# Five token tiles for projection to router, transposes two steps behind the scores, the maximum as bias for three of a step's six heads

**Profiler page.** The page is one execution under the profiler, slowest core; times in us unless marked ns, Lnnn a source line. Parts: engine busy times, 40 slices in busy tenths (PEclk is TensorE's granted clock), DMA queues, the critical chain, the costliest instruction groups (busy, mean ns, idle before and its releaser), DMA issues. The chain is left out here.

```text
span 175.8 us, 3428 instructions
## 1 busy us (share of the span) xinstructions
PE 154.2 (88%) x1234; PEld 138.1 (79%) x1234; DVE 116.7 (66%) x278; ACT 92.5 (53%) x192; POOL 96.5 (55%) x100
## 2 busy tenths in 40 slices
PE   6999998998799598599999799789989999999840
PEld 2689797997687486588878698579979999999830
DVE  0399799949869567349684726297576665688642
ACT  3465994372776447217888755433546346333500
POOL 7891196399336895956879791045333334444101
PEclk9999999999999999799999879999999999999995
DMA  5999986200600033020000000000000000000101
GB/s 157 345 320 240 279 221 181 80 0 4 175 6 2 6 89 89 4 80 9 4 0 0 4 2 0 4 0 0 2 4 0 0 0 6 0 0 4 50 0 50
DMA packets 4400, 10.62 MB, mean 60 GB/s; under 512 B 608, under 2 KB 1312, under 8 KB 4384
## 3 DMA queue, kind: packets, MB, share of 16 engines
q1 hardware_dynamic: 4384, 10.41, 20.7%
HBM read 9.96 MB, written 0.44 MB: 59 GB/s over the span
## 5 line engine op out<-in xcount | busy, mean ns | idle before, releaser
L362 POOL TENSOR_TENSOR reg_r<-reg_q,reg_r 128x288 fp32r<-128x288 f32 x22 | 18.2, 828 | 25.8 <-ACT reg_r L572 25.8
L311 POOL TENSOR_TENSOR reg_w<-stage,reg_w 128x768 fp32r<-128x768 f32 x12 | 23.5, 1971 | 7.5 <-ACT reg_w L416 7.5
L572 ACT ACTIVATE reg_r<-reg_q 128x288 fp32r<-128x288 f32 x24 | 10.7, 444 | 29.6 <-DVE reg_q L877 29.6
L340 POOL TENSOR_TENSOR reg_p<-reg_p,rinv 108x648 f32<-108x648 f32 (+1 forms) x12 | 15.0, 1252 | 10.6 <-DVE rinv L781 10.6
L856 DVE TENSOR_SCALAR reg_q<-ps,bup 128x288 f32<-128x288 f32 x24 | 12.4, 517 | 8.7 <-PE ps L1056 8.6
L1220 PE MATMUL ps<-wout,oT 128*108 128x192 f32 (+1 forms) x72 | 15.3, 371 | 1.0 <-DVE w2T L847 1.0
L1052 PE MATMUL ps<-reg_r,reg_w 128*128 128x288 f32 x48 | 15.0, 312 | 0.0
L1220 PEld LDWEIGHTS ps<-wout,oT 128*108 128x108 f32 (+1 forms) x72 | 13.2, 195 | 2.0 <-issue 1.2
L1056 PE MATMUL ps<-reg_r,reg_w 128*128 128x288 f32 x48 | 14.2, 295 | 0.0
L1053 PE MATMUL ps<-reg_r,reg_w 128*128 128x288 f32 x48 | 14.1, 295 | 0.0
L1055 PE MATMUL ps<-reg_r,reg_w 128*128 128x288 f32 x48 | 14.1, 294 | 0.0
(11 more groups left out here) (197 smaller groups left out, 484.8 us busy)
## 6 DMA issues: line engine op xcount, KB each, us to landing
reg_x<-xw_in SPq DMA_DIRECT2D x6, 416.0 KB, 6.2
stage<-w_gu_a SPq DMA_DIRECT2D x4, 384.0 KB, 4.7
stage<-w_gu_b SPq DMA_DIRECT2D x8, 192.0 KB, 3.7
stage<-w_qkv_a SPq DMA_DIRECT2D x3, 384.0 KB, 10.2
stage<-w_qkv_b SPq DMA_DIRECT2D x6, 192.0 KB, 10.1
stage<-w_down SPq DMA_DIRECT2D x3, 384.0 KB, 3.4
wout<-w_out SPq DMA_DIRECT2D x1, 576.0 KB, 12.9
out<-reg_q SPq DMA_DIRECT2D x6, 72.0 KB, 1.7
```

What stands on the lines that cost most here:

```text
L311: nc.gpsimd.tensor_tensor(dst[:, 1, :], raw, f(dst[:, 0, :]), ALU.subtract).then_inc(s_wlop, 1)
L340: nc.gpsimd.tensor_tensor(pp, pp, rinv[0:n, u % 2, :].unsqueeze(2).to_broadcast([n, 6, n]), ALU.mult).then_inc(s_p, 1)
L362: nc.gpsimd.tensor_tensor(acts[:, n % NACT, 1], act_f[:, n % 4], f(acts[:, n % NACT, 0]), ALU.subtract).then_inc(s_alo, 1)
```

**Old kernel.**

- median of three runs: 178.46 us (177.28 to 178.48)
- the profiled execution's own time: 177.54 us
- its span in the profile: 175.8 us
- TensorE busy: 154.2 us, 88%
- TensorE, weight loads: 138.1 us, 79%
- VectorE busy: 116.7 us, 66%
- GpSimd busy: 96.5 us, 55%
- ScalarE busy: 92.5 us, 53%
- mean granted clock of TensorE: 0.967

**Computes.**

```python
h = einsum('bnd,de->bne', patchify(x), W) + b               # 16 x 36 tokens, 768 -> 192
q, k, v = heads(h @ w_qkv.T)
q = q * rsqrt(norm(q, axis=1) + 1e-8)                       # norm over the heads
k = k * rsqrt(norm(k, axis=1) + 1e-8)
p = softmax(einsum('bhid,bhjd->bhij', q, k) / scale[:, None, None])
h = layernorm(h + merge(einsum('bhij,bhjd->bhid', p, v)) @ w_out.T + b_out)
logits = h @ Wr + br
vals, idx = top_k(logits, 2)
w = softmax(vals)
gu = minimum(h @ Wgu + bgu, 7.0)                            # all 8 experts
gate, up = gu[..., :192], maximum(gu[..., 192:], -7.0)
down = ((up + 1) * gate * sigmoid(1.702 * gate)) @ Wd + bd
h = layernorm(h + sum(take(down, idx) * w))
```

**Modification.** Projection, LayerNorm, transposition and router run on tiles of 108, 108, 108, 124 and 128 tokens, while attention keeps its six; the outputs of attention for the last two of these tiles are kept in the keys' half of the buffer of queries and keys. Transposes run on the probabilities of k-2 and the product with V on those of k-3, with a third buffer of probabilities. The maximum comes out negated; heads 0 to 2 of a step take it as the bias of an exponential each, heads 3 to 5 by one matmul and one exponential. The router's weights are transposed into one bank for tiles 0 to 2 and one for tiles 3 and 4, and taken out in two batches instead of six. Ahead of attention, ScalarE copies V of tiles 0 to 2 (VectorE copied 0 to 3, now 3 and 4), VectorE adds two of GpSimd's squares, a Sqrt on one column stands ahead of the first root, and GpSimd's parts of pieces 6 and 7 of the weights wait for the norms of the first tile. Two later weight pieces, 15 and 16, are converted behind the loop.

```diff
+TSIZES = [GRP, GRP, GRP, 124, 128]
+TOFFS = [0, GRP, 2 * GRP, 3 * GRP, 3 * GRP + 124]
+LATE = 3
+NE = HB + 1
...
+        Pr2 = sb("Pr2", [128, 6 * GRP])
...
+        def probabilities(u):
+
+            return (Pr[:, 0], Pr[:, 1], Pr2)[u % 3]
+
+        def o_tiles(g):
+
+            if g < LATE:
+                return oT[:, g % 2, :, 0:SIZES[g]]
+            o = OFFS[g] - OFFS[LATE]
+            return qk[:, NP:2 * NP, o:o + SIZES[g]]
+
+        W_BATCH = [(0, 1, 2), (3, 4)]
...
 # ScalarE, ahead of attention
+            nc.scalar.activation(warm[:, :], sm[:, C_SCALE:C_SCALE + 1], ACT.Sqrt)
             act.wait_ge(s_const, 1)
+            root(0)
             square(10)
-            root(0)
             square(11)
             first_root(0)
+            v_evac(0)
+            v_evac(1)
             root(1)
             first_root(1)
+            v_evac(2)
...
             def exps(u):
                 n = SIZES[u // 2]
+                act.wait_ge(s_mx, u + 1)
+                if u >= 3:
+                    act.wait_ge(s_pt, u - 2)
+                b = s_bank(u)
+                for h in range(HB):
+                    nc.scalar.activation(probabilities(u)[0:n, h * n:(h + 1) * n], ps[0:n, b, h * n:(h + 1) * n],
+                                         ACT.Exp, bias=f(mx_r[0:n, u % 2, h:h + 1])).then_inc(s_e, 1)
                 act.wait_ge(s_sub, u + 1)
-                if u >= 2:
-                    act.wait_ge(s_pt, u - 1)
-                b = s_bank(u)
-                nc.scalar.activation(Pr[0:n, u % 2, 0:6 * n].rearrange("p (b n) -> p b n", b=2),
-                                     ps[0:n, b:b + 2, 0:HB * n], ACT.Exp).then_inc(s_e, 1)
+                nc.scalar.activation(probabilities(u)[0:n, HB * n:6 * n], ps[0:n, b + 1, 0:HB * n], ACT.Exp)\
+                    .then_inc(s_e, 1)
...
             for k in range(0, NU):
                 exps(k)
-                if k in (9, 11):
-                    w2_hi(k // 2 - 4)
-                if k >= 2:
-                    o_evac(k - 2)
-                if k >= 1:
-                    pt_evac(k - 1)
-                if k >= 5 and k % 2 == 1:
-                    h1_evac(k // 2 - 2)
-                if k >= 7 and k % 2 == 1:
-                    choose(k // 2 - 3)
+                if k == 10:
+                    h1_evac(2)
+                if k >= 3:
+                    o_evac(k - 3)
+                if k >= 2:
+                    pt_evac(k - 2)
+                if k in (6, 8):
+                    h1_evac(k // 2 - 3)
+                if k in (8, 11):
+                    choose((k - 8) // 3)
                 if k in (0, 2, 4):
                     w_hi(8 + k // 2)
-                if k >= 6:
+                if 6 <= k < 10:
                     w_hi(k + 5)
...
 # VectorE
             def row_max(u):
                 if u >= 2:
-                    dve.wait_ge(s_sub, u - 1)
+                    dve.wait_ge(s_e, NE * (u - 1))
...
-                                     X).then_inc(s_mx, 1)
+                                     X, negate=True).then_inc(s_mx, 1)
...
 # GpSimd, ahead of attention
+            pool.wait_ge(s_qn, 1)
             w_lo(6)
+            pool.wait_ge(s_kn0, 1)
             w_lo(7)
...
 # TensorE
             def subtract_max(u):
                 pe.wait_ge(s_mx, u + 1)
-                for i in range(2):
-                    last = mm(ps[0:n, b + i, 0:HB * n], minus_r[0:n, 0:n],
-                              mx_r[0:n, u % 2, HB * i:HB * i + HB].unsqueeze(2).to_broadcast([n, HB, n]),
-                              start=False, stop=True, skip_group_check=True)
-                last.then_inc(s_sub, 1)
+                mm(ps[0:n, b + 1, 0:HB * n], ident_r[0:n, 0:n],
+                   mx_r[0:n, u % 2, HB:2 * HB].unsqueeze(2).to_broadcast([n, HB, n]),
+                   start=False, stop=True, skip_group_check=True).then_inc(s_sub, 1)
...
                     scores(k + 1)
                 if k == 0:
                     v_proj(5)
-                if k in (9, 11):
-                    w_transpose(k // 2 - 4)
+                if k == 10:
+                    h1_transpose(2)
+                if k == 11:
+                    logits(2)
+                    gate_up(0)
+                if k >= 3:
+                    weighted(k - 3)
                 if k >= 2:
-                    weighted(k - 2)
-                if k >= 1:
-                    p_transpose(k - 1)
-                if k >= 6 and k % 2 == 0:
+                    p_transpose(k - 2)
+                if k in (6, 8):
+                    h1_transpose(k // 2 - 3)
+                if k in (4, 6, 8):
+                    project(k // 2 - 2)
+                if k in (7, 9):
                     logits(k // 2 - 3)
-                if k >= 5 and k % 2 == 1:
-                    h1_transpose(k // 2 - 2)
-                if k >= 3 and k % 2 == 1:
-                    project(k // 2 - 1)
+            gate_up(1)
+            weighted(9)
+            p_transpose(10)
+            project(3)
             weighted(10)
             p_transpose(11)
-            gate_up(0)
-            logits(3)
-            gate_up(1)
+            gate_up(2)
             weighted(11)
-            h1_transpose(4)
-            gate_up(2)
-            w_transpose(2)
-            project(5)
+            h1_transpose(3)
+            w_transpose(0)
+            gate_up(3)
             spread(0)
...
+            project(4)
             spread(2)
...
+            h1_transpose(4)
             gate_up(6)
...
+            logits(3)
+            logits(4)
             gate_up(8)
```

More of the change, by code:

```diff
@@ L103, in vit_layer @@
         mask_rf = rnorm[:, 1, 0:HB * GRP]
-        h1 = sb("h1", [128, 2, D + DB])
+        reg_h = sb("reg_h", [128, 2 * (D + DB)])
+        h1 = reg_h[:, :].rearrange("p (a n) -> p a n", a=2)
+        filler = reg_h[:, 0:BANK // 2].bitcast(bf16)
         w2T = sb("w2T", [128, T], f32r)
@@ L150, in two, with o_stationary @@
             return ap.rearrange("p (a n) -> p a n", a=2)
+        def probabilities(u):
[5 more added lines that the diff above has]
+            return qk[:, NP:2 * NP, o:o + SIZES[g]]
+        def o_stationary(i, m):
+            if i < LATE:
+                return oT[:, i % 2, m, 0:TSIZES[i]]
+            o = TOFFS[i] - TOFFS[LATE]
+            return qk[:, NP + m, o:o + TSIZES[i]]
+        W_BATCH = [(0, 1, 2), (3, 4)]
         s_x = [sem(f"s_x{i}") for i in range(NC)]
@@ L224, in s_bank, with lg_col, wt_bank @@
             return 2 * (u % 2)
-        O_BANK, W_COL = 6, HB * GRP
-        L_BANK, HT_COL, LG_COL = 7, 0, W_COL + GRP
+        O_BANK = 6
+        L_BANK, HT_COL, LG_COL = 7, 0, 480
         ACC = 4
         B_BANK = O_BANK
+        def lg_col(g):
+            return LG_COL + 8 * (g == NTT - 1)
         def ht_bank(g):
-            return O_BANK if g < 4 else L_BANK
-        def wt_bank(g):
-            return O_BANK if g == 2 else L_BANK
+            return O_BANK if g < 2 else L_BANK
+        def wt_bank(b):
+            return (O_BANK, L_BANK)[b]
         def place(n):
@@ L321, in _ @@
                 w_lo(k)
-            for m in range(7, 12):
+            for m in range(7, 10):
                 add_square(m)
@@ L338, in probs @@
                 pool.wait_ge(s_rinv, u + 1)
-                pp = Pr[0:n, u % 2, 0:6 * n].rearrange("p (h j) -> p h j", h=6)
+                pp = probabilities(u)[0:n, 0:6 * n].rearrange("p (h j) -> p h j", h=6)
                 nc.gpsimd.tensor_tensor(pp, pp, rinv[0:n, u % 2, :].unsqueeze(2).to_broadcast([n, 6, n]),
@@ L368, in _ @@
             for k in range(0, NU):
-                if k >= 4 and k % 2 == 0:
-                    root(k // 2 - 2, SIZES[k // 2 - 2], s_ve, s_rstd)
+                if k in (5, 7, 9):
+                    root(k // 2 - 2, TSIZES[k // 2 - 2], s_ve, s_rstd)
                 probs(k)
@@ L373, in _ @@
                     k_norm(2 + k // 2)
-                if k >= 6 and k % 2 == 0:
+                if k >= 7 and k % 2 == 1:
                     gap_exp(k // 2 - 3)
@@ L377, in _ @@
                     w_lo(8 + k // 2)
-                if k >= 7:
+                if 7 <= k < 11:
                     w_lo(k + 4)
+            root(3, TSIZES[3], s_ve, s_rstd)
+            w_lo(15)
+            act_lo(0)
             w_lo(16)
[L381 to L384, removed]
             act_lo(1)
             act_lo(2)
+            root(4, TSIZES[4], s_ve, s_rstd)
             act_lo(3)
-            gap_exp(4)
             act_lo(4)
             act_lo(5)
-            gap_exp(5)
-            for n in range(6, LAST_LO):
+            act_lo(6)
+            gap_exp(3)
+            gap_exp(4)
+            for n in range(7, LAST_LO):
                 act_lo(n)
@@ L595, in _ @@
                 exps(k)
-                if k in (9, 11):
-                    w2_hi(k // 2 - 4)
+                if k == 10:
+                    h1_evac(2)
+                if k >= 3:
+                    o_evac(k - 3)
                 if k >= 2:
-                    o_evac(k - 2)
```

(112 more changed lines are left out.)

166 lines of the change are left out of this document (74 added, 92 removed).

**Estimate beforehand.** The prediction took TensorE to have no slack in attention and to bound the expert stretch. Savings of 11 us on TensorE, less 5.5 us for ScalarE and GpSimd, gave 178.5 - 11 + 5.5 = about 173 us, range 168.5 to 177.

**After the run.** Faster: a run takes 6.4% less time than it did.

The changed kernel takes 0.9363 of the time before (95% interval 0.9296 to 0.943), 11.4 us less of 178.47 us. That is more than the predicted 5.5 us by a factor of two. Beside the experiments, in another group of runs, the ratio was 0.9395 (0.9311 to 0.9478).

A forecast was written before the change was run, and what follows sets the result against it.

The forecast's parts named there:

- The waits for the scaled probabilities and the slow projections behind them: Attention on TensorE: transposes one step later remove 3.5 of 5.5 us waits and 2 of 2.6 us lost by two projections.
- The maximum's matmul: Attention steps on TensorE: one of two maximum matmuls goes; two span 0.51 us, so twelve steps save about 3 us.
- the charge for ScalarE: Attention steps: split exponentials take 1.23 us against 0.70, 6.3 us over twelve; ScalarE paces late steps, charged 4 us.
- Five tiles: TensorE: five token tiles for six save one projection, a pair of transposes and a set of logits, about 2.5 us.
- GpSimd hides 1.5 us in the early steps: Early attention steps: GpSimd's own work, about 3 us a step, hides another 1.5 us of the gain.
- The clock: TensorE in attention: its clock fell after the 2.5 us wait, granted 0.83 on average from 70 to 80 us, slowing the projection.

**Why the prediction had the right side and half the size.**

The kernel was forecast 5.5 us faster and became 11.4 us faster, 0.9363 of its time before. The main cause is two things that add up. Five token tiles for six with a new late schedule, together with the work moved ahead of attention, are worth about 6.5 us: with VectorE's old order and the early transposes put back, and only these and the bias new, the kernel took 0.9636 of the time before (0.9555 to 0.9716). With the maximum taken as before too, its fastest run was 169.91 us, against a median of 177.31 us of the old kernel. The rest, 4.9 us, came with the order of VectorE's work and the late transposes, and the order was what counted: making the sum of the exponentials before the LayerNorm, and nothing else, took the old kernel to 0.9782 of its time, 3.9 us less.

Two steps of the prediction failed. Its mechanism had the late transposes take TensorE's waits away; the runs put VectorE's order in their place. Its sum gave the five tiles 2.5 us and the work ahead of attention nothing; together they were worth about 6.5 us, and these 4 us are the larger part of the 5.9 us by which the forecast missed. Step by step:

- **The waits for the scaled probabilities and the slow projections behind them, -5.5 us: size near, cause wrong.** The prediction put them down to the transposes standing one step behind the scores. With the transposes put back there, all else as changed, the kernel took 0.9307 of the time before, no slower than the changed kernel, and the long wait stayed away. The cause was VectorE: it made the LayerNorm of a finished tile ahead of the sum, and so GpSimd's scaling started late and ran beside a VectorE operation, 2.51 us for 1.27. With both the transposes and the order taken back the wait returned (2.20 us, the projection behind it 3.51 us) and the ratio rose to 0.9636. The wait was read up to GpSimd, its last releaser, and not one engine further. The order was worth 3.9 us on the old kernel and about 5.8 us on the new one with early transposes; that the size came out near 5.5 us is luck. Whether late transposes alone would have hidden the wait was not run.
- **The maximum's matmul, -3 us, and the charge for ScalarE, +4 us: the net near, the matmul mis-sized.** With two matmuls and one exponential again the kernel took 0.9275 (0.9198 to 0.9351), so the bias gained nothing. Two such matmuls and one stand 0.44 and 0.30 us ahead of the next matmul, so one saves 0.14 us a step, at most 1.7 us in twelve, and not 3. It gives 0.5 us back in the step where ScalarE also does the router's choice. ScalarE does matter: one more 0.44 us exponential in a step made the ratio 0.9645, about 5 us; in its trace 1.8 us of it lies in the steps, and most of the rest where TensorE's granted clock was 0.51.
- **Five tiles, -2.5 us: too small.** The work of one tile on TensorE is about that: doing it again moved the later work by 2.1 us, and the runs by 3.4 us with the clock low elsewhere. But from the ninth step's scores on, to a matmul well inside the experts' stage, the changed kernel is 4.5 us faster (13.49 + 47.09 us against 11.45 + 44.59). VectorE's order alone shortened the same stretch of the old kernel by 1.8 us, so the two gains can't simply be added; but with the old order, the early transposes and the two subtractions put back the stretch is still 5.5 us shorter than before (11.0 + 44.1 us). The prediction left out what the last tiles' router work had cost around them: behind the last scores TensorE waited 3.8 us and waits 1.7 us now. That the new schedule itself does this is read from the traces; it was not tried apart from the tiles.
- **The start: not in the sum at all.** The work moved ahead of attention, ScalarE's copies of V above all, lets the first scores start at 45.47 us for 47.35. At like clock 1.2 us of it lasts, by one pair of traces.
- **GpSimd hides 1.5 us in the early steps: not shown.** From the scores of the first step to those of the seventh the changed kernel needs 21.42 us for 20.77. But its clock was low in this stretch. In the run that does one tile's work on TensorE twice, which differs only behind this stretch and had the full clock in it, the same stretch took 19.77 us. TensorE's waits in it are for VectorE's maximum. One of VectorE's multiplications is stretched there beside GpSimd, 2.05 us for 0.82, so GpSimd may stand behind these waits; no run tried it.
- **The clock: no loss saved in sum.** The mean granted clock is 0.965 after and 0.967 before. The low stretch moved to 54 to 62 us. Against a run with the full clock there, it had cost 1.7 us by the eighth step's scores and 0.4 us by the ninth's.

Summed by the runs: about 6.5 us (5.1 to 7.9 by the interval) for the tiles with their schedule, the work ahead of attention and the bias, and the other 4.9 us for VectorE's order with the late transposes. How the tiles and the work ahead of attention share the 6.5 us was read from the traces alone.

**What to carry to other kernels.**

When an engine waits for a chain that crosses several engines, look at what the first of them did instead: here a LayerNorm of 0.7 us queued ahead of a sum cost the kernel 3.9 us. A change that takes out a tile takes out the handshakes around its work as well, and they can be worth as much as the work. Price a matmul by the distance to the next one and not by its own span: the two subtractions spanned 0.51 us, and leaving one out saved 0.14 us. Trading it for three small activations gained nothing over the whole kernel.

**What the runs showed of the hardware.**

- **GpSimd and VectorE stretch each other.** A 108x648 multiplication on GpSimd takes 1.27 us alone and 2.51 us beside a two-input VectorE multiplication of 128x648, which keeps its 0.82 us. Beside another GpSimd multiplication, of 128x648 and 1.56 us, it was the VectorE one that took 2.08 to 2.22 us, and GpSimd's kept its time. The Trainium skill, GPSIMD Engine Reference, "Specifications", has the two engines share their SBUF interfaces and names VectorE instructions with two SBUF inputs as a case of contention; these traces agree. The start does not tell which of the two is stretched: GpSimd had started first both where it was the one that doubled (69.58 us, VectorE 70.14) and where it was not (70.52 us, VectorE 70.69). What decides stays open.
- **A low clock costs by where it falls.** Executions of nearly the same instructions had a granted clock of 0.57 from 54 to 62 us and 1.00 from 84 to 95, or 1.00 and 0.69. Early it cost 1.7 us at first and 0.4 us one step on, late 3.0 us. The projection of twelve matmuls took 2.12 us at full clock and 3.04 to 3.80 us where the clock was low for a part of it.
